# The low half of the rotated query goes from VectorE to GpSimd

## The edit

`turned_low` leaves the program of VectorE and becomes a loop of GpSimd, which waits for the same high half and does the same subtraction. VectorE's products wait for GpSimd's low half of turn i - 2, where they waited for VectorE's own. The products and their sum stay on VectorE.

```diff
+        def low_pool(ph, pool):
+
+            for i in range(2 * NB):
+                s, j = i // NB, i % NB
+                low = q_stack[D:P, s, 512 * j:512 * (j + 1)]
+                pool.wait_ge(*ph.after("turned_high", i + 1))
+                if i >= 1:
+                    pool.wait_ge(*ph.own("turned_low"))
+                nc.gpsimd.tensor_tensor(low.bitcast(F32R), rt1[D:P, i % 2, :], low, ALU.subtract).then_inc(*ph.mark("turned_low"))
...
                         pool.wait_ge(*ph.own("rows_cleared"))
+                    low_pool(ph, pool)
                     ph.leave(pool)
...
-                    def turned_low(i):
-
-                        s, j = i // NB, i % NB
-                        dve.wait_ge(*ph.after("turned_high", i + 1))
-                        low = q_stack[D:P, s, 512 * j:512 * (j + 1)]
-                        nc.vector.tensor_tensor(low.bitcast(F32R), rt1[D:P, i % 2, :], low, ALU.subtract)\
-                            .then_inc(*ph.mark("turned_low"))
...
                         if i >= 2:
-                            dve.wait_ge(*ph.own("turned_low"))
+                            dve.wait_ge(*ph.after("turned_low", i - 1))
...
-                        if i >= 1:
-                            turned_low(i - 1)
                         dve.wait_ge(*ph.after("rot_ready", i + 1))
...
-                    turned_low(2 * NB - 1)
                     ph.leave(dve)
```

## What the kernel has to compute

```python
pe = positional_encoding(S, D)
q = (x @ Wq + bq).reshape(B, S, H, dh)
k = (x @ Wk + bk).reshape(B, S, H, dh)
p = (pe @ Wpos).reshape(S, H, dh)
content_score = jnp.einsum('bshd,bthd->bhst', q + u_bias, k)
pos_score = jnp.einsum('bshd,thd->bhst', q + v_bias, p)
pos_score = rel_shift(pos_score)
score = (content_score + pos_score) / np.sqrt(D).astype(np.float32)
attn = jax.nn.softmax(score, axis=-1)
```

## The kernel as it stood

| | |
|---|---|
| median of three runs | 4546.33 us (4545.92 to 4553.45) |
| profiled execution, its time | 4556.06 us |
| its span | 4554.2 us |
| granted TensorE clock, mean | 0.902 |
| TensorE busy | 3782.4 us (83%) |
| VectorE busy | 2640.4 us (58%) |
| ScalarE busy | 2405.8 us (53%) |
| GpSimd busy | 197.1 us (4%) |

### One profiled run, no edit

How to read it: one execution, slowest core, us unless ns; L and a number is a source line. 1 busy time by engine, 2 the same in 40 slices (tenths; PEclk the granted TensorE clock), 3 DMA queues, 4 the chain that set the end, 5 groups by cost and what they waited for, 6 DMA issues and landing times. The chain is left out here.

```text
span 4554.2 us, 72523 instructions
## 1 busy us (share of the span) xinstructions
PE 3782.4 (83%) x28004; PEld 2762.2 (61%) x28004; DVE 2640.4 (58%) x5800; ACT 2405.8 (53%) x4223; POOL 197.1 (4%) x480
## 2 busy tenths in 40 slices
PE   7887876889888874798888786798888886798887
PEld 6665644568565643486657563486656563486656
DVE  5556748465545749455544657555545658455545
ACT  4454757466342656365452459365452559365452
POOL 0000000000100000000100000000100000000100
PEclk9998988999888986899898898899898898899898
DMA  3000000000000000000000000000000000000000
GB/s 105 3 3 0 2 20 1 1 1 2 1 1 5 1 19 1 1 2 1 1 1 1 5 19 2 1 2 1 1 1 1 5 1 1 1 2 1 1 1 4
DMA packets 28793, 25.24 MB, mean 6 GB/s; under 512 B 10630, under 2 KB 27014, under 8 KB 28042
## 3 DMA queue, kind: packets, MB, share of 16 engines
q1 hardware_dynamic: 28442, 20.60, 1.7%
HBM read 19.02 MB, written 1.57 MB: 5 GB/s over the span
## 5 line engine op out<-in xcount | busy, mean ns | idle before, releaser
L756 ACT ACTIVATE big<-ps,negmax 128x1024 f32<-128x1024 f32 (+1 forms) x672 | 600.1, 900 | 195.9 <-DVE negmax L789 195.9
L742 ACT COPY big<-ps 128x512 f32<-128x512 f32 x864 | 468.9, 591 | 303.9 <-PE ps L683 300.3
L789 DVE TENSOR_REDUCE negmax<-ps 128x1 f32<-128x1536 f32 x336 | 589.9, 1757 | 34.8 <-PE ps L655 18.3
L683 PE MATMUL ps<-cst,big 128*128 128x128 f32 x4032 | 501.1, 274 | 35.0 <-ACT big L756 34.8
L683 PEld LDWEIGHTS ps<-cst,big 128*128 128x128 f32 x4032 | 443.3, 140 | 51.5 <-ACT big L756 44.5
L456 PE MATMUL ps<-cst 128*128 128x512 f32 x592 | 313.2, 687 | 89.2 <-issue 40.8
L1280 DVE TENSOR_REDUCE row_max<-ps 128x1 f32<-128x512 f32 (+3 forms) x384 | 221.4, 590 | 185.4 <-PE ps L1134 91.9
L699 PE MATMUL ps<-big,v 128*32 128x128 f32 (+1 forms) x8064 | 321.9, 277 | 8.1 <-DVE ctxt L1300 6.0
L1652 ACT ACTIVATE big<-ps 85x512 f32<-85x512 f32 x192 | 113.4, 593 | 309.1 <-PE ps L1927 309.1
L699 PEld LDWEIGHTS ps<-big,v 128*32 128x32 f32 (+1 forms) x8064 | 233.5, 113 | 63.2 <-ACT big L742 53.8
L456 PEld LDWEIGHTS ps<-cst 128*128 128x128 f32 x592 | 126.5, 221 | 239.1 <-issue 199.7
(11 more groups left out here) (426 smaller groups left out, 7347.6 us busy)
## 6 DMA issues: line engine op xcount, KB each, us to landing
rw<-in_w_route SPq DMA_DIRECT2D x128, 64.5 KB, 1.9
cst<-in_consts SPq DMA_DIRECT2D x1, 1994.0 KB, 16.3
cst<-in_consts SPq DMA_DIRECT2D x2, 768.0 KB, 23.1
out_dram<-res SPq DMA_DIRECT2D x4, 384.0 KB, 2.8
experts_in<-in_consts SPq DMA_DIRECT2D x1, 1360.0 KB, 28.1
qup<-in_patches SPq DMA_DIRECT2D x4, 260.0 KB
hall<-in_pe_low SPq DMA_DIRECT2D x2, 384.0 KB, 10.0
hall<-in_pe_up SPq DMA_DIRECT2D x2, 384.0 KB, 11.4
```

Of the source, the lines that this page charges most:

```text
L683: ins = nc.tensor.transpose(turned_bank(kind, u, g)[:, i * P:(i + 1) * P], prob[:, slot_of(kind, u), (4 * g + i) * P:(4 * g + i + 1) * P], ...
L742: copy(pt[:, slot_of(kind, u), g, 0:n], turned_bank(kind, u, g)[:, 0:n]).then_inc(*ph.mark(copier(kind, g)))
L756: nc.scalar.activation(prob[:, slot_of(kind, u), cols], src[:, cols], ACT.Exp, bias=bias, accum_out=part_sum[:, u, k:k + 1]).then_inc(*ph. ...
L789: nc.vector.tensor_reduce(negmax[:, u:u + 1], flat[:, 0:n], AX.X, ALU.max, negate=True)\
```

## Forecast, written ahead of the run

The prediction took VectorE to bound the loop and a chain of engines the tail. Each phase saves 3.6 - 0.7 = 2.9 us, eight phases 23 us, so 4523 us, placed at 4524, range 4517 to 4534.

## Measured

Run time stayed within half a per cent, down by 0.43%.

The changed kernel takes 4525.87 us, the median of five runs (4525.15 to 4535.65), against 4547.86 us before (five runs, the three on record before among them): 22.0 us less, a ratio of 0.9957 with a 95% interval of 0.9945 to 0.9969, which is 14 to 25 us. The prediction was 4524 us. The two profiled executions differ by more, 4554.2 and 4523.3 us in span; runs of one kernel spread over 8 to 10 us here, and the profiled one of before, 4556.06 us, lies above all five.

A forecast was written before the change was run, and what follows sets the result against it.

The forecast's parts named there:

- VectorE set the pace of the projection loop: Loop of each phase: VectorE has no idle time, so five low halves removed save 5 x 0.72 = 3.6 us.
- TensorE lies just at VectorE's new pace: Loop: TensorE's 2.6 us a turn was estimated just at VectorE's new pace, so nearly all the saving comes through.
- The tail, from the last sum to attention's first matmul, pays 0.7 us a phase: End of each phase: the sixth low half takes GpSimd about 1.4 us against 0.69 on VectorE, adding 0.7 us.
- GpSimd's pass hides in the loop: Loop: GpSimd's low half adds no time, because its result is wanted two turns later.
- The way to slower: Loop: SBUF conflict with GpSimd costs VectorE five 1.4 us passes a phase, about 4579 us; chance of slower 0.05.
- TensorE restarts at the lower clock: Attention's start: TensorE's idle stretch shrinks from 8.1 to some 6.5 us, clock still lower, no gain counted.

## Review

### Why the prediction was right

The main cause: VectorE set the pace of the projection loop, in which each of six turns has low parts, two products and their sum on VectorE, and each low half of the query that left it gave back its whole 0.72 us. Five a phase in eight phases are 28.8 us; read from the timelines, the eight loops together are 28.8 us shorter (171.7 to 142.9 us). With GpSimd making the low halves but VectorE running a pass of the same size for nobody, the kernel took 4555.03 us, a ratio of 1.0009 (0.9994 to 1.0024) to the kernel before: VectorE's occupancy carries the gain, not the earlier place of the sum.

- **TensorE lies just at VectorE's new pace.** This held for the last three turns of a phase: VectorE takes 2.58 us there from sum to sum (855.38 to 857.96), and TensorE's six matmul calls took 2.57 us where nothing held them up (845.89 to 848.46). In the first three, where VectorE writes two low parts a turn, it takes 3.46 us (849.33 to 852.79), so TensorE has room. A weight load of TensorE's still waited 0.57 us for VectorE's product. Whether the next pass taken off VectorE would pay in full, no run shows.
- **The tail, from the last sum to attention's first matmul, pays 0.7 us a phase, because the sixth low half stays on the chain to attention and GpSimd is slower.** The mechanism held, the size was a little off: GpSimd's pass was put at about 1.4 us by the length of another product, and measured 1.27 us. That product's 1096 ns would give 1.46 us by length; GpSimd's three other groups of the same shape took 0.99 to 1.01 us, which gives about 1.3. The tail grew by 0.62 us, 5.0 us in all. With only the sixth pass back on VectorE every tail returned to 2.79 or 2.80 us.
- **GpSimd's pass hides in the loop.** It did, in every turn: VectorE never waited for a low half. The reason given, that the result is wanted two turns later, is only half of it. The pass must also stay clear of VectorE's sum. With a second subtraction of GpSimd behind each of four low halves the kernel took 4542.16 us, and the sum in the first phase 1.01 to 1.08 us in place of 0.69 where they met; with a fill of the same length in its place the sum was 0.69 us again and the eight phases took 170.1 us, as without it. In the changed kernel as it stands GpSimd begins 1.42 us after a sum has begun and ends about when the next begins (856.80 + 1.28 = 858.08 us, the sum at 857.96), so the two hardly meet. The prediction did not look at where GpSimd's pass would fall, so that they hardly meet was luck.
- **The way to slower, GpSimd and VectorE holding each other up in SBUF, at 4579 us.** It does exist but was stated too broadly: the products and low parts, with one input in PSUM, ran at their old 0.68 to 0.75 us beside GpSimd. Of VectorE's passes in this loop only the sum, with both inputs in SBUF, was held up.
- **TensorE restarts at the lower clock.** It did: idle for 6.58 us in place of 8.10 us, it restarted attention at a granted clock of 0.50, the lower of its two levels (1.2 of 2.4 GHz), as before at 0.51. With the idle time cut to 5.95 us it was 0.50 still. No gain came from there.

Together 28.8 - 5.0 = 23.8 us, where the prediction had 23, against 23.9 us in the eight phases and 22.0 us by the medians.

The Trainium skill, "SBUF — State Buffer", section "Who interferes with whom", states that a VectorE instruction with two SBUF inputs contends with a GpSimd instruction that reads SBUF, "not with one that only writes it". The runs here agree on both sides: the sum at 1.08 us beside the subtraction, 0.69 us beside the fill. The same section of the Trainium skill says that the order of issue decides which of the two is blocked. The trace agrees there too, with the sum at 1.08 us when GpSimd was first, and GpSimd at 1.77 us when the sum was.

### What to carry to other kernels

When an engine without idle time sets a loop's pace, a pass taken off it is worth its start-to-start time in every turn (here 0.72 us), even if its new engine needs nearly twice as long, as long as the result is wanted late and no other engine's pace is reached first. The copy of that pass at the end of the loop is another matter: there it is a link of the chain, and the faster engine is idle; leaving the five in the loop on GpSimd and that one on VectorE gave a tail of 2.79 us in place of 3.42. Before GpSimd takes a pass, look which of VectorE's instructions beside it read two operands from SBUF, and lay it beside those that read one of their operands from PSUM.

### What the runs showed of the hardware that was not expected

- GpSimd's subtraction and VectorE's sum hold each other up, and which of them pays depends on the start: a sum that began 0.53 us before GpSimd's end (848.84 against 848.10 + 1.27) took 0.39 us longer, and a GpSimd pass that began 0.07 us after a sum took 0.50 us longer. Meetings of 0.1 us left no mark (a sum at 855.60 against GpSimd's end at 854.44 + 1.27).
- A VectorE pass of 0.68 or 0.69 us is followed by the next after 0.61 us or after 0.72 us. With a pass put back on VectorE behind the sum, the second product, the sum, that pass and the low part start 0.72 us apart each (853.51, 854.23, 854.95, 855.67); before, the second product, the low half, the sum and the low part start 0.71, 0.72 and 0.61 us apart (857.05, 857.76, 858.48, 859.09). These 0.12 us a turn, five times, are most of the 0.65 us by which the loop with the pass put back is longer than the loop of before. What decides between the two spacings, no run separates.
